# Query-major score products of a second attention, moved to two row halves of the array

**Trace summary.** How to read it: one execution, slowest core, us unless ns; L and a number is a source line. 1 busy time by engine, 2 the same in 40 slices (tenths; PEclk the granted TensorE clock), 3 DMA queues, 4 the chain that set the end, 5 groups by cost and what they waited for, 6 DMA issues and landing times.

```text
span 308.8 us, 5874 instructions
## 1 busy us (share of the span) xinstructions
PE 265.1 (86%) x2048; PEld 131.9 (43%) x2048; DVE 188.1 (61%) x659; ACT 144.0 (47%) x273; POOL 92.2 (30%) x108
## 2 busy tenths in 40 slices
PE   0799998685979999999998999989998498858991
PEld 0345665473534344344433343334443255524551
DVE  3280957869697567777876568667772136613440
ACT  1167555342144555566554555656665133313440
POOL 2543691616002300003200202002045501675533
PEclk9999999798695899999998799999999969997998
DMA  6980456230837189410007999021008902566500
GB/s 184 415 378 2 126 150 149 83 102 1 207 101 174 33 270 303 124 32 2 0 3 229 405 355 256 14 74 35 2 6 287 374 14 80 166 231 224 169 22 7
DMA packets 20812, 44.69 MB, mean 145 GB/s; under 512 B 1670, under 2 KB 15757, under 8 KB 19824
## 3 DMA queue, kind: packets, MB, share of 16 engines
q1 hardware_dynamic: 9296, 30.63, 31.0%
q10 hardware_dynamic: 9824, 10.00, 11.2%
q0 software_dynamic: 1664, 3.69, 3.4%
HBM read 30.90 MB, written 13.93 MB: 145 GB/s over the span
## 4 chain that ended last, share of the span: by engine, by line
PE 46%; ACT 7%; DVE 6%; issue 5%; DMA 3%; another core or an unknown queue 2%; POOL 1%; POOLq 0%; DVEq 0%
PE banks L1310 9%; PE banks L1296 8%; PE banks L1226 7%; PE banks L1291 5%; PE banks L1376 5%; ACT p_region L716 4%; DVE scores_unused L977 3%; ACT q_region L700 3%; PE banks L1091 2%; PE banks L1403 2%; PE banks L1097 2%; DMA binned_dram<-token_rows,mask_bias 1%; PE banks L1392 1%; DMA q_region<-binned_dram,mask_bias 1%
## 5 line engine op out<-in xcount | busy, mean ns | idle before, releaser
L977 DVE CUSTOM_DVE_ANT_0 scores_unused<-banks,mask_bias 128x512 bf16<-128x512 f32 x128 | 83.0, 688 | 27.9 <-PE banks L1226 26.3
L716 ACT ACTIVATE p_region<-banks 128x1024 f32<-128x1024 f32 x64 | 65.2, 1021 | 63.3 <-PE banks L1296 60.9
L487 POOL TENSOR_TENSOR ln_rstd<-ln_var_eps,minus_half 128x2 f32<-128x2 f32 x16 | 12.2, 764 | 127.0 <-DVE ln_var_eps L785 127.0
L1226 PE MATMUL banks<-k_region,q_region 80*128 80x512 bf16 x128 | 42.6, 409 | 1.7 <-DVE max L977 1.3
L1296 PE MATMUL banks<-q_region,k_region 80*128 80x256 bf16 x256 | 40.8, 284 | 0.0
L1310 PE MATMUL banks<-p_region,values 128*9 128x256 f32 x512 | 35.6, 399 | 2.3 <-DVE mask_bias L903 2.3
L1291 PE MATMUL banks<-mask_bias_by_key,ident_bf 64*64 64x512 bf16 x256 | 27.3, 415 | 1.1 <-ACT q_region L700 0.6
L1296 PEld LDWEIGHTS banks<-q_region,k_region 80*128 80x128 bf16 x256 | 20.3, 100 | 17.3 <-issue 15.5
L1376 PE MATMUL banks<-k_region,q_region 128*64 x64 | 24.2, 505 | 2.3 <-issue 1.5
L1377 PE MATMUL banks<-k_region,q_region 128*64 128x352 f32 x64 | 24.3, 506 | 0.0
L569 POOL DMA_INDIRECT binned_dram<-token_rows,mask_bias x8 | 8.2, 1022 | 49.9 <-issue 49.9
(11 more groups left out here) (146 smaller groups left out, 447.8 us busy)
## 6 DMA issues: line engine op xcount, KB each, us to landing
binned_dram<-ctx_region ACTq DMA_DIRECT2D x2, 4626.0 KB, 24.5
k_region<-experts_dram SPq DMA_DIRECT2D x17, 544.0 KB, 3.7
k_region<-k_parts_dram SPq DMA_DIRECT2D x4, 1152.0 KB
k_region<-experts_dram SPq DMA_DIRECT2D x1, 3808.0 KB, 19.2
q_region<-q_parts_dram SPq DMA_DIRECT2D x12, 192.0 KB
k_region<-mask1k_dram SPq DMA_DIRECT2D x1, 2048.0 KB, 12.0
k_region<-mask_dram SPq DMA_DIRECT2D x1, 2048.0 KB, 16.2
k_parts_dram<-q_region SPq DMA_DIRECT2D x4, 384.0 KB, 2.8
```

The source lines that it names most:

```text
L716: a.activation(pt[:, u % 2, j, :, :].rearrange("p (c t) q -> p c (t q)", c=2), ps[:, c:c + 2, :], ACT.Exp, scale=float(D1) ** -0.5).then_i ...
L977: return v.tensor_tensor_reduce(out=junk[:, q, :], in0=scores, in1=m1b[:, QT * (u // 4) + q, :], scale=1.0, scalar=-3e38, op0=ALU.add, op1 ...
L1226: return m.matmul(out, qst[0:R, (u * GH + j) * SQ + q * P:(u * GH + j) * SQ + (q + 1) * P], kst[0:R, (u * GH + j) * SK:(u * GH + j + 1) * ...
```

**Starting point.**

| what | value |
|---|---|
| time, median of 3 runs (lowest to highest) | 311.48 us (307.73 to 313.71) |
| the profiled execution: its time, its span | 310.58 us, 308.8 us |
| mean granted clock of TensorE | 0.937 |
| TensorE busy (matmul) | 265.1 us, 86% |
| TensorE weight loads | 131.9 us, 43% |
| VectorE busy | 188.1 us, 61% |
| ScalarE busy | 144.0 us, 47% |
| GpSimd busy | 92.2 us, 30% |
| DMA moved | 44.69 MB |
| query-major products (L1226), 128 | 42.6 us busy |
| maxima (L977), 128 | 83.0 us busy |

**Task.**

```python
def _L1_xattn_ref(q, k, v, mask, wQ_w, wQ_b, wK_w, wK_b, wV_w, wV_b, wO_w, wO_b):
    qh = _split_heads(q @ wQ_w.T + wQ_b)       # 4 batches, 16 heads, 256 queries, 8 dims
    kh = _split_heads(k @ wK_w.T + wK_b)       # 512 keys
    vh = _split_heads(v @ wV_w.T + wV_b)
    scores = jnp.einsum('bhsd,bhtd->bhst', qh, kh) / math.sqrt(D_K)
    scores = jnp.where(mask == 0, jnp.float32(-1000000000.0), scores)
    attn = jax.nn.softmax(scores, axis=-1)
    out = jnp.einsum('bhst,bhtd->bhsd', attn, vh)
    out = out.transpose(0, 2, 1, 3).reshape(q.shape[0], -1, D_MODEL)
    return out @ wO_w.T + wO_b
```

**Patch.** Query tile 0's product contracts over rows 0 to 63, query tile 1's over rows 64 to 127. The eight rows of maxima move from rows 0 to 7 to rows 64 to 71. Rows 0 to 63 take eight of the nine pairs of parts, rows 72 to 79 the ninth (key-major products still contract over rows 0 to 79), and rows 80 to 127 take six pairs again. Each batch's stacked keys come by seven loads (one before) and its queries by seven (three before). A pair waits until both maxima of the pair before are taken; before, each product waited for the maximum of its own bank.

```diff
+TILE_ROWS = 64
+MAX_AT = slice(TILE_ROWS, TILE_ROWS + MROWS)
+LEADING = ((0, 0, 3), (24, 1, 3), (48, 2, 2), (TILE_ROWS + MROWS, 2, 1))
+AGAIN = ((R, 0, 3), (R + 24, 1, 2), (R + 40, 2, 1))
+PART_LOADS = len(LEADING + AGAIN)
...
-                sp.dma_start(kst[MROWS:R, b * H1 * SK:(b + 1) * H1 * SK],
-                             scrK[b].rearrange("i (d h) n -> (i d) (h n)", h=H1).unsqueeze(1)
-                             .broadcast_to([SPLIT * D1, SPLIT, H1 * SK])).then_inc(k_in[b], 16)
+                for at, i, n in LEADING + AGAIN:
+                    sp.dma_start(kst[at:at + n * D1, b * H1 * SK:(b + 1) * H1 * SK],
+                                 scrK[b, i].rearrange("(d h) n -> d (h n)", h=H1).unsqueeze(0)
+                                 .broadcast_to([n, D1, H1 * SK])).then_inc(k_in[b], 16)
...
-                for i in range(SPLIT):
-                    at = MROWS + i * SPLIT * D1
-                    sp.dma_start(qst[at:at + SPLIT * D1, b * H1 * SQ:(b + 1) * H1 * SQ],
-                                 scrQ[b].rearrange("j (d h) n -> d j (h n)", h=H1)).then_inc(q_in[b], 16)
+                for at, i, n in LEADING + AGAIN:
+                    first = at == TILE_ROWS + MROWS and SPLIT - 1
+                    sp.dma_start(qst[at:at + n * D1, b * H1 * SQ:(b + 1) * H1 * SQ],
+                                 scrQ[b, first:first + n].rearrange("j (d h) n -> (j d) (h n)", h=H1)).then_inc(q_in[b], 16)
...
-                return m.matmul(out, qst[0:R, (u * GH + j) * SQ + q * P:(u * GH + j) * SQ + (q + 1) * P],
-                                kst[0:R, (u * GH + j) * SK:(u * GH + j + 1) * SK], start=True, stop=True)
+                r = slice(TILE_ROWS * q, TILE_ROWS * (q + 1))
+                return m.matmul(out, qst[r, (u * GH + j) * SQ + q * P:(u * GH + j) * SQ + (q + 1) * P],
+                                kst[r, (u * GH + j) * SK:(u * GH + j + 1) * SK], start=True, stop=True)
...
-                    n = 2 * (h - LEAD) + q
-                    if n >= 2:
-                        pe.wait_ge(sq_used, n - 1)
+                    if h > LEAD:
+                        pe.wait_ge(sq_used, 2 * (h - LEAD))
```

More of the change, by code:

```diff
@@ L400, in keys_back @@
                 sp.wait_ge(k_wr, 16 * (b + 1))
-                sp.dma_start(k_raw[0:MROWS, b * 4096:(b + 1) * 4096].rearrange("p (u n) -> p u n", u=GROUPS),
+                sp.dma_start(k_raw[MAX_AT, b * 4096:(b + 1) * 4096].rearrange("p (u n) -> p u n", u=GROUPS),
                              sel_d[0:MROWS, :].unsqueeze(1).broadcast_to([MROWS, GROUPS, GH * SK // 2])).then_inc(k_in[b], 16)
-                sp.dma_start(kst[MROWS:R, b * H1 * SK:(b + 1) * H1 * SK],
-                             scrK[b].rearrange("i (d h) n -> (i d) (h n)", h=H1).unsqueeze(1)
-                             .broadcast_to([SPLIT * D1, SPLIT, H1 * SK])).then_inc(k_in[b], 16)
+                for at, i, n in LEADING + AGAIN:
+                    sp.dma_start(kst[at:at + n * D1, b * H1 * SK:(b + 1) * H1 * SK],
+                                 scrK[b, i].rearrange("(d h) n -> d (h n)", h=H1).unsqueeze(0)
+                                 .broadcast_to([n, D1, H1 * SK])).then_inc(k_in[b], 16)
             def queries_out(b):
-                sp.dma_start(q_raw[0:MROWS, b * 2048:(b + 1) * 2048].rearrange("p (u n) -> p u n", u=2),
+                sp.dma_start(q_raw[MAX_AT, b * 2048:(b + 1) * 2048].rearrange("p (u n) -> p u n", u=2),
                              sel_d[MROWS:2 * MROWS, :].unsqueeze(1).broadcast_to([MROWS, 2, 1024])).then_inc(q_in[b], 16)
@@ L697, in minus_max_rows @@
                 arrived(act, f"X{u}")
-                src = half(f"X{u}")[:, 0:P].bitcast(BF16)[0:MROWS, :]
-                dst = qst[0:MROWS, u * GH * SQ:(u + 1) * GH * SQ].rearrange("p (j q) -> p j q", j=GH)
+                src = half(f"X{u}")[:, 0:P].bitcast(BF16)[MAX_AT, :]
+                dst = qst[MAX_AT, u * GH * SQ:(u + 1) * GH * SQ].rearrange("p (j q) -> p j q", j=GH)
                 emptied(a.activation(dst, src.unsqueeze(1).broadcast_to([MROWS, GH, SQ]), ACT.Copy), f"X{u}")
@@ L1224, in score_q @@
             def score_q(u, j, q, out):
-                return m.matmul(out, qst[0:R, (u * GH + j) * SQ + q * P:(u * GH + j) * SQ + (q + 1) * P],
-                                kst[0:R, (u * GH + j) * SK:(u * GH + j + 1) * SK], start=True, stop=True)
+                r = slice(TILE_ROWS * q, TILE_ROWS * (q + 1))
+                return m.matmul(out, qst[r, (u * GH + j) * SQ + q * P:(u * GH + j) * SQ + (q + 1) * P],
+                                kst[r, (u * GH + j) * SK:(u * GH + j + 1) * SK], start=True, stop=True)
             def batch_in(b):
-                pe.wait_ge(k_in[b], 32)
-                pe.wait_ge(q_in[b], 64)
+                pe.wait_ge(k_in[b], 16 * (1 + PART_LOADS))
+                pe.wait_ge(q_in[b], 16 * (1 + PART_LOADS))
             pe.wait_ge(ident_in, 16)
@@ L1320, in turn_max @@
                 for q in range(QT):
-                    last = m.transpose(out[0:MROWS, q * P:(q + 1) * P], nm1[:, u % 2, q, :, :].rearrange("p a j -> p (a j)"), identB)
+                    last = m.transpose(out[MAX_AT, q * P:(q + 1) * P], nm1[:, u % 2, q, :, :].rearrange("p a j -> p (a j)"), identB)
                 filled(last, f"X{u}")
```

**Estimate beforehand.** TensorE was taken to bound the second attention's loop: 12 us gained on pairs, less 3 for the tied wait and 2 for the first batch's loads, net about 7, giving 304.5 us, range 298.5 to 312.

**Effect.** New time over old: 1.134, so slower.

| what | before | after |
|---|---|---|
| time, median of 10 runs each (lowest to highest) | 309.43 us (307.48 to 313.71) | 351.49 us (346.99 to 355.66) |
| ratio, 95% interval | | 1.134 (1.128 to 1.140) |
| span of the profiled execution | 308.8 us | 349.4 us |
| mean granted clock of TensorE | 0.937 | 0.879 |
| first query-major product, last one (start) | 70.2, 225.6 us | 108.2, 264.3 us |

The kernel became 13% slower. The three spans of the table split the loss of 40.6 us: 38.0 before the first query-major product (108.2 - 70.2), 0.7 from the first to the last of them (156.1 against 155.4), 1.9 behind.

The account below looks back on a forecast made before the run.

Parts of the forecast that it names:

- The gain on TensorE: Second attention's loop: a query-major pair on two halves takes about 0.30 us, not 0.52; 58 pairs save 12 us.
- The tied wait: Query-major pairs wait for both maxima of the pair before; rounds where VectorE has other work lose 3 us in all.
- The loads: Query loads grow from 72 to 120 rows, seven in place of three; TensorE waits 2 us for the first batch.
- The 301 GB/s: Profiled DMA rate used for the query loads: 384 KB more per batch take 1.3 us.
- Later batches have slack: Loads after the first batch: their growth was given no cost, only the first batch's 2 us.
- The way to the other side: Loop: tied pair keeps TensorE waiting, lower clock costs 13 us of 130; 318 us with late loads; chance of slower 0.11.

**Why the prediction was wrong.**

The forecast was 304.5 us, a gain of about 7; measured were 351.5, a loss of 42 (13%). The main cause is the loads of the stacked keys, which hold up the first queries behind them in SyncE's queue: the first query-major product starts at 108.2 us in place of 70.2, with TensorE idle 37.4 us ahead of it. With the second batch's keys moved behind the first queries (and the rows ordered by dimension), it started at 74.8.

- **The gain on TensorE: right for the pair, too high for the sum.** The prediction took a pair of products from 0.52 to about 0.30 us and counted 12 us for 58 pairs. The pair takes 0.32 us. With the change's loads in both (rows ordered by dimension, each product waiting for its own bank), products on halves took 319.8 us and on full rows 328.5: 8.7 us, and 11.7 from the first to the last product. That the latter is so near 12 is in part luck: an estimated 7 of it are TensorE's clock, 0.95 against 0.91 in that stretch. Against a kernel on full rows whose clock was 0.95 too (the kernel before with the copies outermost in its loads), halves were ahead by 4.0 us there.
- **The tied wait, priced at 3 us: not found.** A pair that waits for both maxima of the pair before was to cost 3 us. Letting each product wait for its own bank again gave 319.8 us against 318.1 with the tied wait. TensorE waited less for maxima and the end didn't come sooner.
- **The loads, priced at 2 us for the first batch: the step that failed.** It priced the query loads alone. From their issue to the first product it is 10.1 us in place of 6.3, 3.8 more; the other 34.2 of the 38.0 us passed before they were issued, behind the key loads. Three things were wrong in the step.
  - The rate. The 301 GB/s came from a later stretch with mostly other transfers. The new key loads put the copies outermost, three, two or one of them, and in the stretches read two or three DMA engines were busy, at 49 to 82 GB/s. The diff showed this: the old load led with 24 rows, the new one with the number of copies. With the rows ordered by dimension, and nothing else, the changed kernel took 318.1 us: 33.4 of the 42 us are the order. In the kernel before, putting the copies outermost cost 13 us.
  - What was counted. Only the queries' extra 384 KB were priced. The keys, which the prediction leaves out, grow by 768 KB a batch, and two batches of them stand in the queue ahead of the first queries' write. At eight engines, the repeated parts still cost 20.6 us: 328.5 with their loads and 307.9 without, both on full rows.
  - "Later batches have slack" did not hold for these loads either. The changed kernel waits 2.9 us at each of two later batches (with the rows ordered by dimension and own-bank waits, at none), and when the second batch's keys were put behind the first queries, the first pair came at 74.8 us, but the second batch came 16.6 us late and the time was 326.9.
- **The way to the other side: wrong in its mechanism.** It had TensorE's clock fall in the loop because the tied pair makes it wait. The clock did fall, to 0.879 on average, and was at the lower level (0.50, 1.2 GHz) while TensorE stood idle from 80 to 100 us; but that is the wait for the loads. From the first to the last product it was 0.91 against 0.92 before, and the stretch took 156.1 us, with the loads' later waits in it, against 155.4.

Step by step from the kernel before: the change's loads with rows ordered by dimension +18.5 (against 310.0, the kernel before run beside it), halves -8.7, tied wait -1.7 (not told from none), copies outermost +33.4, together +41.5 beside the measured 42.1. Each step is the difference of two kernels that follow each other, so the sum has to come out; it orders the loss and proves nothing by itself.

What stays open: whether the 20.6 us of the repeats come from their bytes or from three more loads a batch; what the halves are worth apart from the clock (8.7 us with it, 4.0 between first and last product at equal clock); and whether another way of filling rows 80 to 127 would leave that as a net gain.

**What to carry to other kernels.**

Price a changed load by its own shape: look at the outermost dimension of both sides, count the DMA engines that this leaves it, and take the rate from a row of such a load, not from the busiest stretch. Then ask what is queued behind it: here a small write on the path waited for two batches of keys, of which the second wasn't needed yet. A faster inner loop pays only if the data that feed its new shape arrive as early as before; repeating operands on more rows is a cost in DMA that belongs into the sum first.

**What the runs showed of the hardware.**

- More engines on one load gave less each. From shares and rates of the windows: three engines (share 0.19) moved 82 GB/s, 27 each; eight (0.52) moved 139, 17 each; the old kernel's load (0.71, some 11 busy) moved 164, 14 each. That going from three engines to eight gave 1.7 times the rate and not 2.7 was not expected. It is not the whole reason why the reordered loads still held up the queries: at the same 139 GB/s, without the repeated parts, they did not. The Trainium skill, page "DMA: Bandwidth & Descriptors", section "Specifications", gives about 27 GiB/s (29 GB/s) per engine; the 27 GB/s on three engines come near it, the 17 and 14 on eight and more do not.
- Two products of 64 rows by 128 columns and 512 columns of data each, on the two row halves, overlap for the most part: 0.32 us for the pair and its way to the next line, against 0.52 for two products of 80 rows.
- The order of rows in a load decided how many DMA engines carried it: with the copies outermost the share was 0.19 in the changed kernel and in the old one, with the eight dimensions outermost 0.52, with 24 rows 0.71.
